# A convolution layer: fewer moving columns for the dots, r in its final columns, edge additions for two groups at once

## What was changed

The dots' matmuls move the 36 columns that are read instead of all 128. TensorE multiplies p in two pieces, columns 0 to 125 and then column 127 to place 126, so that r stands where it is added; ScalarE's relu and VectorE's addition of r are one operation over 127 columns each. Pool's two edge additions are made once for two groups, behind the odd one, and VectorE's wait counts pairs.

```diff
@@ gpsimd
                 pool.tensor_tensor(xs[:, :, 1:end], xs[:, :, 1:end], p[:, :, 0:end - 1], ALU.add)
-                pool.tensor_tensor(xs[:, :, 0:1], xs[:, :, 0:1], p[:, :, SIDE - 1:SIDE], ALU.add)
-                pool.tensor_tensor(xs[:, :, end:SIDE], xs[:, :, end:SIDE], p[:, :, end:SIDE], ALU.add)\
-                    .then_inc(C["p_added"], 1)
+                if g % 2:
+                    p, xs = (t[:, (g - 1) * BANK:(g + 1) * BANK].rearrange("p (s j) -> p s j", j=SIDE) for t in (shifted, strip_raw))
+                    pool.tensor_tensor(xs[:, :, 0:1], xs[:, :, 0:1], p[:, :, SIDE - 1:SIDE], ALU.add)
+                    pool.tensor_tensor(xs[:, :, end:SIDE], xs[:, :, end:SIDE], p[:, :, end:SIDE], ALU.add)\
+                        .then_inc(C["p_added"], 1)
@@ scalar
-                    act.activation(group(relu_r, g), bank(r_bank[g % 2]), ACT.Relu, bias=b2).then_inc(C["relu_r"], 1)
+                    r = bank(r_bank[g % 2]).rearrange("p (s j) -> p s j", j=SIDE)
+                    act.activation(cols(relu_r, g)[:, :, 0:SIDE - 1], r[:, :, 0:SIDE - 1], ACT.Relu, bias=b2)\
+                       .then_inc(C["relu_r"], 1)
@@ vector
-                    dve.wait_ge(C["p_added"], g + 1)
+                    dve.wait_ge(C["p_added"], g // 2 + 1)
                     r, xs = cols(relu_r, g), cols(strip_raw, g)
-                    dve.tensor_tensor(xs[:, :, 0:last - 1], xs[:, :, 0:last - 1], r[:, :, 0:last - 1], ALU.add)
-                    dve.tensor_tensor(xs[:, :, last - 1:last], xs[:, :, last - 1:last], r[:, :, last:SIDE], ALU.add)\
+                    dve.tensor_tensor(xs[:, :, 0:last], xs[:, :, 0:last], r[:, :, 0:last], ALU.add)\
                        .then_inc(S[CONV]["x_new"], 1)
@@ tensor
-                    last = pe.matmul(ps[:, dots_bank[g % 3], u * 128:(u + 1) * 128], strip(strip_raw, SPG * g + u),
-                                     w1_scaled[:, :], start=True, stop=True)
+                    last = pe.matmul(ps[:, dots_bank[g % 3], u * 128:u * 128 + RPS * TAPS], strip(strip_raw, SPG * g + u),
+                                     w1_scaled[:, 0:RPS * TAPS], start=True, stop=True)
@@ tensor
-                    pe.matmul(bank(r_bank[g % 2]), w2_blocks, group(shifted, g), start=True, stop=True).then_inc(C["r"], 1)
+                    p, r = cols(shifted, g), bank(r_bank[g % 2]).rearrange("p (s j) -> p s j", j=SIDE)
+                    pe.matmul(r[:, :, 0:SIDE - 2], w2_blocks, p[:, :, 0:SIDE - 2], start=True, stop=True)
+                    pe.matmul(r[:, :, SIDE - 2:SIDE - 1], w2_blocks, p[:, :, SIDE - 1:SIDE], start=True, stop=True)\
+                      .then_inc(C["r"], 1)
```

## The program it belongs to

```python
t = relu(c1(x))
y = jnp.concatenate([x[:, :1], x[:, 1:] + t[:, :-1]], axis=1)
u = relu(c1(y))
z_main = u + jnp.roll(y, 1, axis=1)
z = jnp.concatenate([z_main[:, :H - 2], u[:, H - 1:H] + y[:, H - 2:H - 1], y[:, H - 1:H]], axis=1)
v = relu(c2(z))
p = jnp.concatenate([z[:, :, :1], z[:, :, 1:] + v[:, :, :-1]], axis=2)
r = relu(c2(p))
q_main = r + jnp.roll(p, 1, axis=2)
q = jnp.concatenate([q_main[:, :, :W - 2], r[:, :, W - 1:W] + p[:, :, W - 2:W - 1], p[:, :, W - 1:W]], axis=2)
```

## Baseline

| | |
|---|---|
| time, median of 3 runs | 319.07 us (319.06 to 320.14) |
| the profiled execution, its own time | 321.62 us |
| its span in the profile | 319.6 us |
| TensorE busy | 271.0 us (85%) |
| VectorE busy | 225.2 us (70%) |
| Pool busy | 135.8 us (42%) |
| dots of the taps, TensorE, stretch of the span | 196.85 to 204.49 us |
| group loop, from Pool's first addition of v to the last statistics | 213.88 to 238.44 us |
| Pool's large additions of p, 8 | 11.0 us busy |
| Pool's edge additions, 8 of 4 columns and 8 of 8 columns | 4.8 and 2.1 us busy |
| VectorE's large additions of r, 8 | 9.1 us busy |

### Its profile

One profiled execution on the slowest core, in us unless ns is written; L12 is line 12 of the kernel. 1 busy time (PEld: TensorE's weight loads), 2 busy tenths in 40 slices (PEclk: granted clock), 3 DMA queues, 4 the chain that ended last, 5 costly groups with the idle time before them and its releaser, 6 DMA issues.

```text
span 319.6 us, 5430 instructions
## 1 busy us (share of the span) xinstructions
PE 271.0 (85%) x1793; PEld 202.7 (63%) x1793; DVE 225.2 (70%) x597; ACT 158.7 (50%) x308; POOL 135.8 (42%) x172
## 2 busy tenths in 40 slices
PE   3888799999979887997899876989769879999970
PEld 2768355699946773554899446954258745579940
DVE  0577976579279779668595695347998797659655
ACT  2516677684414265673553263055554657676410
POOL 1240088200764400899005660089954019000476
PEclk9999799999996998999799999999999979999995
DMA  7400000000000000000000000000000000000006
GB/s 246 193 2 1 0 1 2 0 2 0 3 1 0 2 0 0 2 1 0 2 0 2 0 3 0 0 2 1 0 0 2 0 1 2 0 2 0 2 32 231
DMA packets 2758, 5.90 MB, mean 18 GB/s; under 512 B 304, under 2 KB 432, under 8 KB 2736
## 3 DMA queue, kind: packets, MB, share of 16 engines
q1 hardware_dynamic: 2448, 4.93, 4.2%
q10 hardware_dynamic: 288, 0.68, 0.7%
HBM read 3.51 MB, written 2.10 MB: 18 GB/s over the span
## 4 chain that ended last, share of the span: by engine, by line
PE 63%; DVE 20%; POOL 7%; issue 5%; ACT 2%; DMA 2%; POOLq 1%; DVEq 0%; SPq 0%; ACTq 0%
PE ps L928 19%; PE ps L971 7%; PE ps L909 7%; PE ps L995 6%; PE ps L979 4%; PE ps L921 4%; DVE stats L615 4%; DVE ab L781 3%; PE ps L989 3%; PE ps L1065 2%; PE ps L1001 2%; POOL strip_raw L439 2%; PE ps L883 2%; DVE sums L656 2%; DMA x<-x_grid 2%
## 5 line engine op out<-in xcount | busy, mean ns | idle before, releaser
L928 PE MATMUL ps<-w_folded,square 64*128 64x320 f32 x384 | 68.2, 482 | 8.5 <-DVE ab L688 4.7
L492 ACT ACTIVATE gates<-ps 128x384 f32<-128x384 f32 x96 | 47.2, 492 | 35.0 <-PE ps L928 32.3
L401 POOL TENSOR_TENSOR ab<-gates,rstd x22 | 29.1, 1363 | 71.0 <-DVEq L763 71.0
L928 PEld LDWEIGHTS ps<-w_folded,square 64*128 64x128 f32 x384 | 33.8, 195 | 34.1 <-DVE ab L688 16.2
L688 DVE TENSOR_TENSOR ab<-ps,gates 128x256 f32<-128x256 f32 x96 | 40.1, 423 | 19.8 <-ACT gates L492 15.7
L781 DVE TENSOR_TENSOR ab<-ps,ab 128x512 f32<-128x512 f32 x24 | 16.0, 680 | 20.4 <-PE ps L1001 20.4
L871 PE MATMUL ps<-params,x 128*128 128x128 f32 x96 | 19.8, 357 | 10.2 <-DMA params<-params_dram 4.4
L615 DVE BATCH_NORM_STATS2 stats<-strip_raw 128x6 f32<-128x512 f32 x32 | 20.6, 679 | 10.8 <-ACT strip_raw L474 10.8
L995 PE MATMUL ps<-w_out_folded,strip_raw 128*128 128x128 f32 x192 | 26.0, 278 | 1.1 <-ACT strip_raw L536 1.1
L536 ACT ACTIVATE strip_raw<-ps x24 | 14.0, 597 | 24.5 <-PE ps L989 24.5
L995 PEld LDWEIGHTS ps<-w_out_folded,strip_raw 128*128 128x128 f32 x192 | 23.3, 192 | 4.1 <-issue 2.3
(11 more groups left out here) (150 smaller groups left out, 543.4 us busy)
## 6 DMA issues: line engine op xcount, KB each, us to landing
x<-x_grid SPq DMA_DIRECT2D x8, 256.0 KB, 6.2
x_new_grid<-x SPq DMA_DIRECT2D x8, 256.0 KB, 2.0
params<-params_dram SPq DMA_DIRECT2D x1, 713.0 KB, 7.5
params<-params_dram ACTq DMA_DIRECT2D x1, 598.5 KB, 5.8
params<-params_dram ACTq DMA_DIRECT2D x1, 64.0 KB, 3.6
```

The costliest lines, as they stand in the source:

```text
L401: pool.tensor_tensor(by_set(group(gate_rstd, g)), gate, r, ALU.mult).then_inc(s["gate_scaled"], 1)
L492: act.activation(dst, src[:, 0:GATES, :, :], ACT.Sigmoid).then_inc(s["gated"], 1)
L928: last = pe.matmul(ps[:, set_bank(t) + b, 0:FOLDED], strip(z_strips, t)[rows, :], w_folded[rows, :], start=True, stop=True)
```

## On the chip

New time over old: 1.0215, so slower.

The changed kernel took 326.7 us (median, 325.25 to 328.76) against 319.06 us before: a ratio of 1.0215, 95% interval 1.0153 to 1.0276. It is slower by 7.6 us.

A forecast was written before the change was run, and what follows sets the result against it. The prediction took TensorE's weight loads to bound the dots, and Pool and VectorE holding each other up to bound the group loop. Sum: 319.07 - 0.1 (dots) - 0.6 (edges) - 0.1 (merged r) + 0.6 (late r) = 318.9 us, range 317.3 to 320.7.

The forecast's parts named there:

- 36 columns instead of 128 save 0.1 us: Dots of the taps on TensorE: loading 128 stationary columns sets the step, so fewer moving columns save only 0.1 us.
- The edge additions of Pool: Group loop: eight fewer edge additions, most in VectorE's shadow and costing some 0.07 us each, save 0.6 us.
- the later additions of r: Group loop: an even group's addition of r waits for the odd group's large addition and shared edges; 0.6 us lost.
- The second piece of r: TensorE, group loop: the second matmul of r costs two more loads, 0.22 us a group, in idle time.
- one addition of r instead of two: VectorE, group loop: merging the two additions of r gains perhaps 0.1 us.
- The way to slower that was named: Group loop: late r delays VectorE's v and Pool, 0.6 us in each of four pairs, 320.7 us; chance of slower 0.24.

## Review

### Why the prediction was wrong

The prediction said 318.9 us, practically no change; the kernel took 326.7 us.

**The step that failed: "36 columns instead of 128 save 0.1 us".** In the dots of the taps, moving 36 columns instead of 128 was to save 0.1 us, because the weight loads set the pace. The stage of the dots, from their first matmul to Pool's first addition of v, went from 17.1 to 25.1 us. The reasoning on the distance from one load to the next was right for the full clock: the load of the 128 stationary columns sets it. When filler matmuls ahead of the narrow dots brought TensorE into them at full clock, their first eight loads took 0.97 us, about 111 ns apart (the last load's 0.19 us taken off, the rest divided by 7), while those of the wide dots in the kernel before stood 112 ns apart. What the prediction left out is that the moving columns, hidden behind the loads and free in time, held TensorE's clock. In the changed kernel, with 36 columns, the granted clock was 0.50 (1.2 instead of 2.4 GHz) all through the dots, and a load came every 213 ns; the shifted sums behind them began at the low clock as well. The Trainium skill has, in "TensorE: Matmul & The Clock Gate", section "LDWEIGHTS (loading the stationary operand)", a load time in nanoseconds of the number of columns divided by 1.2, an estimate of 107 ns for 128 columns. The distance between loads in the traces agrees at full clock (111 ns); at the low clock it does not (213 ns), and the measurement decides.

**The main cause is shown from both sides.** With the dots alone put back to 128 columns, and everything else of the change kept, the kernel took 320.19 us against 319.81 us before (ratio 0.9977 to 1.0055). With the dots alone made narrow in the kernel before, it took 328.55 us. And when six more filler matmuls kept TensorE busy nearly all the time ahead of the narrow dots of the changed kernel, it entered them at full clock and lost it 3.8 us later, in the middle of an unbroken row of them; that kernel took 323.95 us. The same page of the Trainium skill says in its Part 1, on the clock gate, that "activity releases the throttle". In the changed kernel with wide dots the clock fell ahead of the dots and came back 0.5 us into them, with TensorE busy, which agrees with that; the narrow ones show that an unbroken row of busy time in the records is not by itself enough to keep the clock.

**The edge additions of Pool and the later additions of r.** The prediction put 0.6 us of gain on eight fewer edge additions and 0.6 us of loss, mostly at the loop's end, on the additions of r that wait longer, so that the two cancel. The sum held, though no run takes the two apart. The loop over the groups took 24.53 us before and 24.59 us after, and 24.57 us with the wide dots back. Pool's fourth addition of v began 16.6 us into the loop before (213.88 to 230.48) and 15.9 us after (219.22 to 235.13), 0.7 us sooner; from there to the last statistics it took 8.0 us before and 8.7 us after. The large additions hold each other up as before, and the 5.1 us less of edge additions on Pool were for the most part time spent standing behind VectorE. The prediction said that most of the edge additions ran so; in the trace of the kernel before it is eight of the sixteen (0.64 to 0.70 us each), and the others took 0.20 us.

**The second piece of r, and one addition of r instead of two.** They cost and brought nothing that the loop's length shows. The two pieces of a group take 1.11 and 0.28 us on TensorE. The prediction had the second piece in TensorE's idle time. For the most part this fits; once, at Pool's second addition of v, the chain of waits runs through TensorE, and Pool waited 0.2 us there. The 0.1 us that the prediction gave to the merged addition of r can't be told apart.

**The way to slower that was named, late additions of r that delay VectorE's v and so Pool in every pair of groups (320.7 us), came in part, without its price.** VectorE waited 2.6 us in all for the shared edges. In the last two pairs it went from the late addition of r to its addition of v without idle time, and Pool waited 0.75 and 0.62 us for that v. But the loop was not longer (24.53 and 24.59 us).

**One term is left open.** Between the last statistics and the first centring matmul of layer 3 the changed kernel lost 1.2 us: the clock fell at 246.0 us, among the five filler matmuls (ten records) there. Their windows and chain entries are these:

```profile
245.00:246.00 1.00, 1.00 (x10) 0.94 (x8) 0.43 (x3) 0.73 (x2) 0.00 (x0) 1.00 0.06 16
246.00:247.00 1.00, 1.00 (x4) 0.79 (x4) 0.86 (x6) 0.36 (x1) 0.00 (x0) 0.51 0.00 0
```

```profile
245.88 3.95 PE ps L886 x10
249.83 7.14 PE ps L912 x64
```

The same ten records took 2.40 us in the changed kernel with wide dots.

All three profiled executions with narrow dots have this loss, and neither of the two with wide dots. But TensorE's work in this stretch is not changed by the width, and the clock fell at other places in executions of either kind (0.77 from 90 to 105 us in the kernel before, 0.89 in the changed one), so that a link to the dots is not shown.

### What to carry to other kernels

Moving columns that hide behind a weight load cost nothing in time, but here they were what held TensorE's clock: made alone, 36 columns instead of 128 took the kernel from 319.81 to 328.55 us. Before narrowing a run of matmuls that the loads bound, look at the granted clock ahead of it and behind it, and count the price of the low clock. Busy time doesn't show that price: read the distance from one load to the next, and the granted clock, by stage. And before taking small operations from an engine, see whether their busy time is work or standing behind another engine.

### What the runs showed of the hardware that was not expected

- The clock fell with TensorE's records unbroken: in the kernel with more fillers ahead, at full until 3.8 us into the narrow dots, 0.50 from then on to their end.
- It came back in the changed kernel at about 211.9 us, 2.8 us after the shifted sums, with 128 moving columns, had begun (209.10), though these too step by their loads (111 ns apart in the kernel before, at full clock).
- Weight loads came further apart at the low clock: 111 ns at 1.00, 213 ns at 0.50, with the same 36 moving columns.
- Pool's edge additions over two groups took hardly longer than those over one: 0.22 and 0.23 us for 8 and 16 columns, against 0.20 us for an unhindered one of 4 or 8.
